# Products of constants in TensorE's waits, at 46 places of an eight-layer sequence kernel

**Profiler page.** How to read it: one execution, slowest core, us unless ns; L and a number is a source line. 1 busy time by engine, 2 the same in 40 slices (tenths; PEclk the granted TensorE clock), 3 DMA queues, 4 the chain that set the end, 5 groups by cost and what they waited for, 6 DMA issues and landing times.

```text
span 1211.1 us, 19615 instructions
## 1 busy us (share of the span) xinstructions
PE 942.6 (78%) x5900; PEld 652.1 (54%) x5900; DVE 760.3 (63%) x2435; ACT 613.0 (51%) x1170; POOL 402.8 (33%) x443
## 2 busy tenths in 40 slices
PE   0287576985755858888999899899999999777781
PEld 0276555783544734454544465445535578667681
DVE  6775435463573678567776686868866686475542
ACT  0024244645355527588676766466556465435240
POOL 1433542436264354324024222025200222314322
PEclk9997888986877879798979899888978899889896
DMA  7156454543313200210010311000031147547772
GB/s 291 52 177 182 148 176 135 162 125 112 101 44 94 64 16 21 72 53 18 10 28 18 88 42 54 1 1 1 12 92 37 39 127 208 169 124 228 210 224 59
DMA packets 134521, 115.53 MB, mean 95 GB/s; under 512 B 11400, under 2 KB 130192, under 8 KB 134128
## 3 DMA queue, kind: packets, MB, share of 16 engines
q1 hardware_dynamic: 124704, 95.24, 26.8%
q0 software_dynamic: 6144, 12.60, 3.4%
q10 hardware_dynamic: 3568, 6.43, 1.5%
HBM read 95.08 MB, written 21.11 MB: 96 GB/s over the span
## 4 chain that ended last, share of the span: by engine, by line
PE 51%; DVE 15%; ACT 8%; issue 8%; SPq 5%; POOL 5%; DMA 4%; another core or an unknown queue 3%; ACTq 1%; POOLq 0%; DVEq 0%
PE bank L655 10%; PE bank L973 9%; PE bank L597 6%; PE bank L701 5%; PE bank L996 4%; ACT L2090 3%; DMA x_group<-x_slots 2%; SPq L2701 2%; PE bank L740 2%; POOL x_slots L2561 2%; PE bank L604 2%; PE bank L670 2%; SPq L2717 1%; PE bank L586 1%
## 5 line engine op out<-in xcount | busy, mean ns | idle before, releaser
L655 PE MATMUL bank<-xt_group,w_gu 128*128 128x128 f32 (+1 forms) x1440 | 211.2, 299 | 32.0 <-ACT hid L2128 7.7
L655 PEld LDWEIGHTS bank<-xt_group,w_gu 128*128 128x128 f32 (+1 forms) x1440 | 193.9, 206 | 43.0 <-issue 14.6
L2090 ACT ACT_TABLE_LOAD x136 | 174.5, 1283 | 15.2 <-DVE negmax L1524 6.3
L973 PE MATMUL bank<-picked,w_dyn 128*128 128x512 f32 x320 | 147.8, 611 | 0.0
L701 PE MATMUL bank<-w_dn,hid 128*128 128x128 f32 (+1 forms) x720 | 114.9, 297 | 27.2 <-issue 10.0
L701 PEld LDWEIGHTS bank<-w_dn,hid 128*128 128x128 f32 (+1 forms) x720 | 101.4, 210 | 33.3 <-issue 12.5
L2531 POOL TENSOR_SCALAR rstd<-mv 128x4 f32<-128x4 f32 x32 | 6.7, 208 | 299.6 <-DVE mv L1292 298.9
L973 PEld LDWEIGHTS bank<-picked,w_dyn 128*128 128x128 f32 x320 | 60.5, 196 | 76.5 <-issue 76.5
L2644 POOL TENSOR_TENSOR att<-att,lsm 128x512 f32<-128x512 f32 x64 | 67.1, 1068 | 92.2 <-DVE lsm L1712 80.8
L1479 DVE TENSOR_TENSOR hid<-bank,hid 128x256 f32<-128x256 f32 (+1 forms) x80 | 35.2, 452 | 97.3 <-ACT hid L2130 62.7
L2561 POOL DMA_INDIRECT x_slots<-x,pos x64 | 63.7, 996 | 74.5 <-DVE pos L1431 55.9
(11 more groups left out here) (333 smaller groups left out, 1905.2 us busy)
## 6 DMA issues: line engine op xcount, KB each, us to landing
w_gu<-in_ffn SPq DMA_DIRECT2D x60, 342.0 KB
w_gu<-in_ffn SPq DMA_DIRECT2D x60, 256.0 KB
x_group<-x_slots SPq DMA_DIRECT2D x60, 192.0 KB
y_slots<-early SPq DMA_DIRECT2D x60, 192.0 KB
w_dn<-in_ffn SPq DMA_DIRECT2D x60, 192.0 KB
w_dn<-in_ffn SPq DMA_DIRECT2D x60, 128.0 KB
w_gu<-in_ffn SPq DMA_DIRECT2D x60, 128.0 KB
w_dn<-in_ffn SPq DMA_DIRECT2D x60, 64.0 KB
```

The lines of the kernel that those rows point to most:

```text
L655: last = nc.tensor.matmul(bk[0:rows, o:o + 128], w_gate_up(k, st, j, half, f), xt_group[:, group_slot(k, st, g), c:c + 128], start=True, s ...
L973: last = nc.tensor.matmul(bk[:], part("dyn", "ex_w2")[:, h * 384 + at:h * 384 + at + 128], picked[:, 2 * h + t - 1, :], start=False, stop= ...
L2090: A.preload_act_table_set(name)
```

**Old kernel.**

- time, median of 3 runs (lowest to highest): 1216.19 us (1212.38 to 1223.31)
- the profiled execution: own time, span: 1212.93 us, 1211.1 us
- TensorE (PE) busy: 942.6 us, 78%, 5,900 matmuls
- VectorE (DVE), ScalarE (ACT), GpSimd (POOL) busy: 760.3, 613.0, 402.8 us
- mean granted clock of TensorE: 0.871
- chain that ended last, largest shares: PE 51%, DVE 15%, ACT 8%, issue 8%

**Task.**

```python
x = L0_attn_x
x = _layernorm(x + _L0_attn_ref(x, ...))   # A: complex recurrence over the sequence
x = _layernorm(x + _L0_ffn_ref(x, ...))    # B: 8 experts, top 2, silu(gate) * up, down (hidden width 256)
x = _layernorm(x + _L1_attn_ref(x, ...))   # C: two heads of 64, rotary, causal
x = _layernorm(x + _L1_ffn_ref(x, ...))    # D1: latent attention; D2: shared expert and 8 experts (width 128)
x = _layernorm(x + _L2_attn_ref(x, ...))   # E: 16 heads, window of 32
x = _layernorm(x + _L2_ffn_ref(x, ...))    # F: two iterations of shared and routed controllers, halting
x = _layernorm(x + _L3_attn_ref(x, ...))   # G: lookback of 32, top 16, phrase states
x = _layernorm(x + _L3_ffn_ref(x, ...))    # H: 8 experts, top 2, hidden width 342
return x
```

**Change tried.** A string `WARM` has one digit (base 36) for each of 468 places in TensorE's list; 46 of them are not zero, and their sum is 606. At such a place TensorE has taken its bank and, ahead of the wait for its operands, multiplies `ident` by `ones` (both constants, float32, 128x128) that many times, into the last 128 columns of the bank that it is about to fill. Where a wait stood ahead of `begin` (`chunk_turned` and stage A), it now stands behind it.

```diff
+WARM = (
+    "0MLDZ50000000000000000000330000000A07C00000000A00000000WL000000003K000000000000000A000000000000F0000"
...
+            warm_products = iter("".join(WARM))
+
+            def warm(bk):
+
+                for _ in range(int(next(warm_products), 36)):
+                    nc.tensor.matmul(bk[:, 384:512], ident, part("const", "ones"), start=True, stop=True)
+
-            def turned(k, key, src, *drained_by):
+            def turned(k, key, src, *drained_by, wait=None):
 
                 bk = begin(k, key, *drained_by)
+                if wait is not None:
+                    warm(bk)
+                    pe.wait_ge(wait[0].s, wait[0].at(*wait[1]))
                 for t in range(TILES):
                     last = nc.tensor.transpose(bk[:, t * 128:(t + 1) * 128], src(t), ident)
                 last.then_inc(S[k % STREAMS].filled, 1)
 
             def chunk_turned(k, st, norm, src):
                 s = k % STREAMS
-                pe.wait_ge(S[s].normed.s, S[s].normed.at(k, norm))
-                turned(k, (st, "xt"), lambda t: src[:, s, t, :], (S[s].xt_ready, (k, st)))
+                turned(k, (st, "xt"), lambda t: src[:, s, t, :], (S[s].xt_ready, (k, st)),
+                       wait=(S[s].normed, (k, norm)))
...
                 bk = begin(k, (st, "counts"), (T.placed, (k, st, "read")))
+                warm(bk)
                 pe.wait_ge(T.placed.s, T.placed.at(k, st, "counted"))
...
                         bk = begin(k, (st, "turn", n), (T.turned, (k, st, n)))
+                        warm(bk)
                         pe.wait_ge(*group_landing(x_landed, k, st, n))
...
                             bk = begin(k, (st, "up", n), (T.hidden, (k, st, n)))
+                            warm(bk)
                             pe.wait_ge(T.turned.s, T.turned.at(k, st, g))
...
                             bk = begin(k, (st, "gate", n), (T.silu, (k, st, n)))
+                            warm(bk)
                             pe.wait_ge(T.turned.s, T.turned.at(k, st, g))
...
                             down = begin(k, (st, "down", g), (T.y_out, (k, st, g)))
+                        warm(down)
                         pe.wait_ge(T.hidden.s, T.hidden.at(k, st, n))
...
                 bk = begin(k, (st, "pt", u), (X.probs_t, (k, st, u)))
+                warm(bk)
                 pe.wait_ge(X.scaled.s, X.scaled.at(k, st, u))
...
                     if i == 5:
-                        pe.wait_ge(X.conv.s, X.conv.at(k, "out"))
-                        turned(k, ("A", "z"), lambda t: a(A_Z)[:, t * 128:(t + 1) * 128], (T.normed, (k, "a")))
+                        turned(k, ("A", "z"), lambda t: a(A_Z)[:, t * 128:(t + 1) * 128], (T.normed, (k, "a")),
+                               wait=(X.conv, (k, "out")))
```

More of the change, by code:

```diff
@@ L130 @@
     "342352423432435325234252305305453543"
+)
+WARM = (
+    "0MLDZ50000000000000000000330000000A07C00000000A00000000WL000000003K000000000000000A000000000000F0000"
+    "000000A0000000000000000000000004000000000000000000053000000000000000000000070903CZ000000000000000000"
+    "Q0E000Z50500000000000000000000000660000090000B00000000000000N000000000000000000000F00000000000000000"
+    "0000000D0000000000000000000000000000000000000000000000000005000000000000G00000000000000T000600000000"
+    "00000000000000000000000000600Q00080000000C00000000000000000000000000"
 )
```

**Outcome.** Change in run time: +4.6%.

The kernel became slower: 1271.61 us (median of 10, 1266.37 to 1276.39) against 1215.42 us before (median of 10), a ratio of 1.0458 with a 95% interval of 1.0426 to 1.0491. The profiled execution has a span of 1268.9 us, 57.8 us more than before.

A forecast was written before the change was run, and what follows sets the result against it. TensorE, busy in 78% of the span, was taken to bound most of the kernel. Filled waits mend 30 us of low clock, 15 us of it on the chain, less 2 us of overruns: 13 us saved, 1202 us, range 1184 to 1216.

The forecast's parts named there:

- eight products: Timeline reading used as the price: 2.04 us at the low clock, 1.16 at the full one.
- The range of 65 to 150 us: Predicted total time of the 606 products, out of 268 us in which TensorE stands idle.
- They fill waits and move nothing that others wait for unless they overrun: Products go into TensorE's waits of 2 to 10 us; overruns of a few tenths at some places cost 2 us.
- the forecast had 30: Filled waits mend about half of TensorE's low-clock stretches, 30 us of the 60 us that full clock would save.
- 45 us of low clock behind 1000 us: Slices after 1000 us were said to add about 45 us of low clock to some 140 us from 60 to 480.
- The other half of the forecast: Stage F: TensorE always busy yet at clock 0.50, hardly any waits to fill, so nothing expected from the change.
- Roughly half of it stands on the chain: Of the 30 us saved by mended low-clock stretches, 15 us was said to lie on the chain that ended last.
- The way to the other side: Gaps move, fixed counts overrun about 1 us at 20 chain places, clock falls again: about 1230 us; slower by over 1%, 0.08.

The follow-up runs named there:

- the products at the 20 places alone: Changed kernel with products kept only where TensorE had begun them at once (237 of 606), none elsewhere: 1234.12 us, ratio 1.0156 to the kernel before.

**Why the prediction was wrong.**

The change made the kernel 4.6% slower (1271.61 against 1215.42 us) because the products take more of TensorE's time than its waits hold, and because many of them start only after the wait. The forecast was 1202 us, with 8% for slower.

**The size of a product: the step that failed first.** The prediction took "eight products" of 1.16 to 2.04 us from the timeline and gave each of the 606 products 0.11 to 0.25 us (1.16 / 8 would be 0.145). Those eight were instructions of TensorE; a float32 product of the program is two of them, as the count for the same loop says (1,212 for 606). So the price is about 0.23 us at the full clock (35 products of the changed kernel, 70 instructions, took 7.98 us) and 0.46 at the low one (13 products, 26 instructions, took 5.92 us); on average it was 175.2 / 606 = 0.29 us.

```profile
335.35 7.98 PE L595 MATMUL bank<-w_const 128*128 128x128 f32 x70
...
818.23 5.92 PE L595 MATMUL bank<-w_const 128*128 128x128 f32 x26
```

The Trainium skill, FP8 and Floating Point Precision, TensorE Precision Notes, says that true float32 makes four passes through the array; an estimate by it, 128 columns four times at 2.4 GHz, is 0.213 us, and the trace's 0.23 is within a tenth of it. The range of 65 to 150 us was passed by 25, and against waits of a few microseconds that is the difference between fitting and not: over the 46 places the matmuls behind the products came 107.6 us later in sum. With the counts halved and nothing else changed that sum fell to 49.8 us and the ratio from 1.0458 to 1.0056: too many products for their waits is the main cause. Halving also halves what a late start costs, so this run does not measure the size of the bursts by itself.

**"They fill waits and move nothing that others wait for unless they overrun".** It was taken for granted that a product ahead of the wait for its operands runs during that wait. The changed line stands behind `begin`, which waits for the bank, and the bank's last reader is often the very producer of the operands. TensorE was idle for 8.04 us and then did 10.34 us of products with its operands ready. With the bank of four fills changed, the same burst started 16 us earlier, in its wait, and cost nothing there (1264.79 us, ratio 1.0385). With all products that could be put ahead of the bank's wait there, the ratio was 1.0273. This is the second cause. Some counts also stand beside their wait and not in it: 32 products at a turn that had no wait at all in the kernel before delayed it by 8.8 us, though a wait of 9.74 us a little later then fell away.

**The clock.** The mechanism was right, and its size was underrated: the real work of TensorE fell by 58.9 us, where the forecast had 30 (its 45 us of low clock behind 1000 us were a slip too: the mean clock there was 0.87, which makes 55 of 211 us). Work behind a filled wait mostly ran at the full clock. The Trainium skill, TensorE: Matmul & The Clock Gate, What's actually happening, puts it as "the default state is throttled, and activity releases the throttle"; four transposes behind a burst took 0.60 us instead of 1.09, which agrees. Activity did not always release it: the 13 products from 818.23 us ran at a granted clock of 0.50 throughout, with TensorE busy since 813.07 us. The other half of the forecast also held: between 480 and 1000 us, most of it stage F, the granted clock stayed at 0.89.

**"Roughly half of it stands on the chain": neither borne out nor refuted.** With half the products, ahead of the bank's wait, the real work was 37.7 us shorter and the kernel took 1216.4 us, ratio 1.0 (0.9964 to 1.0035). But the 290 products of that kernel took 95.6 us, of which 54.3 us came out of idle time; faster work paid for the rest. So no net gain was left, and no run shows what the faster work would give if the products cost nothing. At one place it gave nothing: there the work ahead had been 1.2 us faster, and the count matmul, which waits for VectorE, came at 43.66 us against 43.48 before.

**The way to the other side** was named: overruns of 1 us at 20 places, 1230 us. It had the overrun right and its size wrong, and it lacked the late start: the delay grew by 107.6 us over 46 places, of which about 50 came back.

Open: the two causes overlap, and their shares are not additive (halving alone takes away 88% of the loss, starting early alone 40%). Open too is one wait of 13.46 us in the changed kernel, close to a quarter of the 57.8 us, for a copy of ScalarE for which the profile names no releaser:

```profile
1174.49 0.48 ACT L2174 COPY xt_group<-bank 128x384 f32<-128x384 f32 x1 [15.17 <-remote]
...
1175.02 2.90 PE L674 MATMUL bank<-xt_group,w_gu 128*114 128x128 f32 x12 [13.46 <-ACT xt_group L2174]
```

The delay jumps at this place by 13.5 us in the changed kernel, by 13.6 with half the products at their old places, by 14.0 with four fills in other banks and by 10.4 with all products ahead of the bank's wait. It does so by at most 1.4 us with the products at the 20 places alone, and with half the products ahead of the bank's wait. So the 13.9 us between the spans with half the products at their old places (1228.6 us) and ahead of the bank's wait (1214.7 us) are about as much as this one wait, and no run isolates it.

**What to carry to other kernels.**

Before filling a wait, ask which semaphore ends it, and whether the filler itself stands behind that semaphore: a product needs a free bank as much as the real work does. Count in the instructions of the profile (float32 is two for each product), price them at the low clock where TensorE has stood still ahead of them, and leave room, since the count is fixed and the gap is not. And compare what the fillers take beyond the idle time with what they give back: here 41 us against 38 us of faster matmuls, and so nothing.

**What the runs showed of the hardware.**

Long bursts of products do not always run back to back. Put ahead of the bank's wait, the 58 instructions that took 9.25 us above took 11.8, because TensorE stood still between the first of them, 2.4 us in sum, waiting for nothing that the profile shows:

```profile
1097.25 0.27 PE L594 MATMUL bank<-w_const 128*128 128x128 f32 x1 [0.19 <-issue]
1097.97 0.36 PE L594 MATMUL bank<-w_const 128*128 128x128 f32 x1 [0.45 <-issue]
1099.39 0.47 PE L594 MATMUL bank<-w_const 128*128 128x128 f32 x2 [1.06 <-issue]
```

Inside its bursts the changed kernel has no such stops; with all products ahead of the bank's wait they add to 12.2 us, with half of them ahead to 6.3.

And a burst that starts after a stand-still can run its own first part at the low clock. The rows of the changed kernel's windows (stretch, length, busy time of PE, PEld, DVE, ACT, POOL, clock, DMA) for the burst of 70 instructions, which followed 8.04 us of idleness, show it rise from 0.50 to 1.00:

```profile
64.92:67.00 2.08, 2.08 (x9) 2.08 (x10) 1.96 (x2) 0.00 (x0) 2.05 (x2) 0.50 0.19 63
67.00:69.00 2.00, 2.00 (x12) 2.00 (x11) 2.00 (x4) 0.00 (x0) 0.72 (x2) 0.50 0.33 100
69.00:71.00 2.00, 2.00 (x17) 2.00 (x17) 1.97 (x2) 0.00 (x0) 0.93 (x1) 0.83 0.54 162
71.00:73.00 2.00, 2.00 (x21) 2.00 (x20) 1.59 (x3) 0.00 (x0) 0.00 (x0) 1.00 0.41 131
```

How long the wait ahead was does not say how long that part is: with half the products, 34 instructions after 9.61 us of idleness took 5.48 us, and 22 after 4.26 us took 4.34. At the very start of the span the clock in these rows is not to be relied on: it reads 1.00 where the first instructions of the burst at 35.65 us took 0.2 us each.

```profile
35.65:37.00 1.35, 1.35 (x6) 1.35 (x7) 1.23 (x2) 0.00 (x0) 1.26 (x1) 1.00 0.00 0
```
